# Joining context products and grouped attention, weighing by pairs, packing expert weights, and rewriting relative attention

**Profiler page.** How to read it: one execution, slowest core, us unless ns; L and a number is a source line. 1 busy time by engine, 2 the same in 40 slices (tenths; PEclk the granted TensorE clock), 3 DMA queues, 4 the chain that set the end, 5 groups by cost and what they waited for, 6 DMA issues and landing times. The chain is left out here.

```text
span 1475.8 us, 30808 instructions
## 1 busy us (share of the span) xinstructions
PE 1320.0 (89%) x11981; PEld 931.1 (63%) x11981; DVE 935.6 (63%) x1899; ACT 848.8 (58%) x1555; POOL 119.9 (8%) x167
## 2 busy tenths in 40 slices
PE   6999997899999965699999996899999999996688
PEld 5888884455555434367666764577777777774578
DVE  6455446679999426555655563788888888872520
ACT  4545543567778852245443441488888888884332
POOL 2000003000000003201111011000000000000100
PEclk9999996779999985799999997799999999997789
DMA  3999985204050023623342407689899999939131
GB/s 112 290 286 303 295 258 144 45 1 67 12 100 2 2 96 113 273 86 121 138 168 95 161 0 294 236 329 366 329 370 333 345 351 343 354 107 313 58 127 48
DMA packets 93055, 275.67 MB, mean 187 GB/s; under 512 B 10044, under 2 KB 62144, under 8 KB 88672
## 3 DMA queue, kind: packets, MB, share of 16 engines
q1 hardware_dynamic: 92928, 273.92, 54.5%
HBM read 228.80 MB, written 45.09 MB: 186 GB/s over the span
## 5 line engine op out<-in xcount | busy, mean ns | idle before, releaser
L678 ACT ACTIVATE gqa_probT<-banks 128x512 f32<-128x512 f32 (+1 forms) x400 | 213.8, 586 | 82.8 <-PE banks L621 82.4
L2158 ACT ACTIVATE biased_scores<-biased_scores,biased_neg_max 128x896 f32<-128x896 f32 x224 | 234.2, 1046 | 24.3 <-DVE biased_neg_max L2195 24.3
L2189 DVE CUSTOM_DVE_ANT_0 biased_scores<-banks,biased_scores 128x896 f32<-128x896 f32 x224 | 243.4, 1089 | 0.4 <-issue 0.4
L688 DVE TENSOR_REDUCE gqa_chunk_max<-banks 128x1 f32<-128x1024 f32 (+2 forms) x186 | 213.6, 1160 | 45.0 <-PE banks L594 41.1
L2110 PE MATMUL banks<-ident,biased_scores 128*128 128x128 f32 x1568 | 222.2, 282 | 0.3
L2110 PEld LDWEIGHTS banks<-ident,biased_scores 128*128 128x128 f32 x1568 | 168.4, 141 | 57.1 <-issue 51.8
L2165 ACT COPY biased_probT<-banks 128x512 f32<-128x512 f32 x224 | 131.2, 586 | 64.6 <-PE banks L2110 64.5
L2124 PE MATMUL banks<-biased_probT,biased_wq_then_v 128*32 128x128 f32 x3136 | 142.7, 280 | 0.0
L638 PE MATMUL banks<-gqa_probT,gqa_v 128*32 128x256 f32 x1568 | 136.8, 416 | 0.4 <-ACT gqa_kept L669 0.2
L2202 DVE COPY biased_probT<-banks 128x384 f32<-128x384 f32 x224 | 123.9, 553 | 15.7 <-PE banks L2110 15.7
L594 PE MATMUL banks<-gqa_keys,gqa_qa 48*128 48x512 f32 (+2 forms) x372 | 98.4, 529 | 14.9 <-PEq L63 5.9
(11 more groups left out here) (329 smaller groups left out, 1731.2 us busy)
## 6 DMA issues: line engine op xcount, KB each, us to landing
biased_scores<-in_bias SPq DMA_DIRECT2D x112, 896.0 KB, 6.8
keys_scratch<-keys_out SPq DMA_DIRECT2D x140, 224.0 KB, 3.7
biased_keys<-keys_scratch SPq DMA_DIRECT2D x16, 1568.0 KB, 9.4
loc_wqkv<-in_loc_Wqkv SPq DMA_DIRECT2D x6, 3072.0 KB, 10.2
biased_scores<-in_moe_W SPq DMA_DIRECT2D x13, 1024.0 KB, 7.5
ctx_tile<-in_ctxT SPq DMA_DIRECT2D x14, 896.0 KB, 6.4
values_scratch<-_then_weights_then_v_raw SPq DMA_DIRECT2D x7, 1792.0 KB, 8.5
_then_weights_then_v_raw<-values_scratch SPq DMA_DIRECT2D x16, 784.0 KB, 9.0
```

Of the source, the lines that this page charges most:

```text
L678: act.activation(probT[n % PT][:, :, :].rearrange("p b s -> p (b s)")[:, 0:wide], c.bank(4 + n % RING)[:, 0:wide], ACT.Exp).then_inc(exped, 1)
L688: dve.tensor_reduce(chunk_max[h % 2][:, r, ch:ch + 1], pair[slot["scan", i] % 2][:, :, 0:wide], AX_XY, ALU.max).then_inc(a_maxed, 1)
L2158: act.activation(region(e), region(e), ACT.Exp, bias=neg_max[h % 2][:, 0:1]).then_inc(exped, 1)
L2189: dve.tensor_tensor_reduce(part, c.ps[:, first:first + 2, 0:HALF_RUN], part, 1.0, LOWEST, ALU.add, ALU.max, unit_max[h % 2][:, n:n + 1]).t ...
```

**Old kernel.**

| What | Value |
|---|---|
| time, median of 3 runs | 1476.89 us (1472.97 to 1479.92) |
| profiled execution, its own time / its span | 1477.53 / 1475.8 us |
| TensorE / VectorE / ScalarE busy | 1320.0 / 935.6 / 848.8 us |
| mean granted clock | 0.928 |
| last context product / first scan of the grouped stage | 229 / 235.16 us |
| one step of the grouped stage, clock 1.0 / 0.5 | 1.25 / 2.16 us |
| relative attention, first to last instruction | 541.8 to 596.9 us |
| biased attention, its first scores / its end | 912.5 to 1346.2 us |
| two units of biased attention | 3.58 us |
| issue of 7 expert loads by SyncE, from 1336.41 | 17.68 us |

**Reference program.**

```python
x = x + xattn0(layernorm(x), ctx)          # grouped: 16 query heads, 4 key heads, 12544 context rows
x = x + attn0(layernorm(x))                # relative attention, 128 rows, 16 heads of 16
x = x + local0(layernorm(x))               # 6 layers
x = x + xattn1(layernorm(x), ctx, bias)    # 16 heads, bias 16 x 128 x 12544, then feed-forward
x = x + recurrence1(layernorm(x))
x = x + experts1(layernorm(x))             # 8 experts, top 2

def attn0(x):
    Q, K, V = x @ W_q + b_q, x @ W_k + b_k, x @ W_v + b_v       # then split by heads
    idx = clip(k - q, -2, 2) + 2
    scores = (Q·K + Q·rel_k_table[idx]) / 4
    attn = softmax(where(k <= q, scores, -1e9))
    out = attn @ V + sum_k attn[q, k] * rel_v_table[idx[q, k]]
    return out @ W_o + b_o
```

**Change tried.** The two stages `context_products` and `shared_attention` become one block, with SBUF shared by offsets (tiles of the first phase become buffers of the second). The first keys of a chunk are stored as soon as two units of it are made, the first two heads' last scans are done within the last chunk, and the loads of the second group's keys wait for 3 scans apiece instead of 5. In the biased attention the products with the values are made for two units at once, from a ring of four buffers instead of two, and the wait for the set values is gone from TensorE's start. The expert weights are packed on the host so that each partition has one contiguous row. Relative attention: the projections place each head in 32 rows (16 of them zero), so that four heads' score products use four row tiles of TensorE; the mask is accumulated in PSUM by a product; keys at distance 0 and 1 are handled apart with the table's differences, and far keys take the table's first row into their bias.

```diff
@@ context_products, shared_attention -> context_and_shared_attention
+            def store_first_keys(i, par):
+                sp.wait_ge(k_low, KU * (2 * i + par) + 2)
...
+                store_first_keys(i, par)
+                if ch == n_chunks - 1:
+                    load_pieces(i)
                 store_keys(i, par)
...
+            sp.wait_ge(next_ones_set, 1)
+            for g in range(1, GH):
+                free, free_at, pace = (b_made, SINGLES * GRP // SET * (g - 1), PACE) if g >= 2 else (a_made, 1, 3)
...
+                if ch + 1 == n_chunks:
+                    act.wait_ge(ctx_low, n_chunks)
+                    act.activation(probT[0][:, 0, 0:1], c.eps[:, 0:1], ACT.Exp)
...
-    HEADSTART = len(FIRST) + 4
+    HEADSTART = 4
@@ relative_attention, TensorE
             for i, n in enumerate("qk"):
-                for m in range(KT):
+                for m in range(4):
                     for k in range(KT):
...
+            for j in range(4):
+                pe.matmul(c.bank(j)[:, :], ident_r[:, :], mask_r[:, :, :].rearrange("s j k -> s (j k)"), start=True, stop=False)
...
+            for m in range(4):
+                for j in range(4):
+                    rows = slice(HEAD_ROWS * j, HEAD_ROWS * j + HD)
+                    mm = pe.matmul(c.bank(j)[:, m * S:(m + 1) * S], qT[rows, m, :], kT[rows, m, 1:1 + S], start=False, stop=(m == 3))
@@ relative_attention, VectorE (cut)
-            chain(band_term(0, sc))
-            chain(band_term(1, t))
-            chain(dve.tensor_tensor(sc[:, :, :], sc[:, :, :], t[:, :, :], ALU.add))
-            chain(dve.tensor_tensor(sc[:, :, :], sc[:, :, :], t2[:, :, :], ALU.add))
-            dve.tensor_tensor(sc[:, :, :], c.ps[:, 0:4, :].rearrange("p b (h s) -> p (b h) s", s=S), sc[:, :, :], ALU.add).then_inc(rel_added, 1)
-            chain(dve.tensor_reduce(mx[:, :], sc[:, :, :], AX_X, ALU.max, negate=True))
+            chain(dve.tensor_reduce(tops[:, 2, :], c.ps[:, 0:4, :].rearrange("s j (m k) -> s (j m) k", k=S), AX_X, ALU.max))
+            for j, bank, made in ((1, 6, 1), (0, 4, 2)):
+                chain(dve.tensor_tensor(by_tile(near_k[:, :, :]), head_rows(c.bank(bank)), ..., ALU.add))
+                chain(dve.tensor_tensor(by_tile(near[:, :, :]), head_rows(c.bank(5)), by_tile(near_k[:, :, :]), ALU.mult))
+                chain(dve.reduce_sum(tops[:, j, :], near[:, :, :], AX_X))
@@ biased_attention
+    RING = 4
-            pe.wait_ge(v_set, 4)
             for e in range(ALL):
                 if e % 2 == 0 and e + A_LEAD < ALL:
                     scores(e + A_LEAD)
                 turn(e)
-                if e > 0:
-                    weigh(e - 1)
-                if e % UNITS == 1 and e > UNITS:
+                if e % 2 == 0 and e > 0:
+                    weigh_two(e - 2)
+                if e % UNITS == 2 and e > UNITS:
                     fold(e // UNITS - 1)
@@ experts
-    sp.dma_start(c.moe_w[n % TILES_KEPT].rearrange("p (k n) -> p k n", n=EF if n % 2 == 0 else D), tiled(w)).then_inc(c.moe_in[n % TILES_KEPT], 16)
+    sp.dma_start(c.moe_w[n % TILES_KEPT], w).then_inc(c.moe_in[n % TILES_KEPT], 16)
```

More of the change, by code:

```diff
@@ L224, in context_products, with scans_before, begins, lowered_after @@
     pairs = n_chunks // 2
-    NB = T // 2 // P
-    VN = KVA
+    HT = T // 2
+    NB = HT // P
+    WIDE = 512
+    NCH = -(-HT // WIDE)
+    UNITS = [(h, ch, r, ch * WIDE, min(WIDE, HT - ch * WIDE)) for h in range(1, SETS) for ch in range(NCH) for r in range(SET)]
+    AU, SCANS = NCH * SET, len(UNITS)
+    STEPS = -(-NB // 2)
+    SINGLES = 2 * STEPS
+    HEADSTART = 4
+    FOLD_AT = 2
+    TURNED = 3
+    PT = 8
+    def scans_before(t):
+        return min(SCANS, HEADSTART + -(-t * AU // STEPS))
+    def begins(t):
+        return range(scans_before(t), scans_before(t + 1))
+    def lowered_after(i):
+        return i // AU if i % AU == 0 else SETS - 1 if i == SCANS - 1 else None
+    def folded_at(t):
+        return t // STEPS - 1 if t % STEPS == FOLD_AT and t > STEPS else None
+    slot, taken = {}, 0
+    for t in range(-1, SETS * STEPS):
+        if t >= 0 and folded_at(t) is not None:
+            slot["fold", folded_at(t)] = taken
+            taken += 1
+        for i in (range(HEADSTART) if t < 0 else begins(t)):
+            slot["scan", i] = taken
+            taken += 1
+            if lowered_after(i) is not None:
+                slot["lower", lowered_after(i)] = taken
+                taken += 1
+    slot["fold", SETS - 1] = taken
     with ExitStack() as ctx:
@@ new lines, in context_and_shared_attention @@
+        qb = [w_space[:, i * SETW:(i + 1) * SETW] for i in range(2)]
+        kept = [c.weights_space[:, 2 * NB * VW + i * SETW:2 * NB * VW + (i + 1) * SETW] for i in range(2)]
+        chunk_max = [c.first_max, sb("gqa_chunk_max1", [S, SET, NCH])]
+        inv = sb("gqa_inv", [S, SET])
+        v_raw = c.gqa_v_raw
+        keys_in = [sem("keys_in0"), sem("keys_in1")]
+        next_ones_set = sem("next_ones_set")
+        v_set, v_placed = sem("v_set"), sem("v_placed")
+        a_made, a_maxed = sem("a_made"), sem("a_maxed")
@@ L238, in context_products, with blocks @@
+        neg_ready, m_made = sem("neg_ready"), sem("m_made")
+        b_made, exped, weighed = sem("b_made"), sem("exped"), sem("weighed")
+        acc_kept, fold_made, inverted = sem("acc_kept"), sem("fold_made"), sem("inverted")
+        pair = [c.ps[:, 0:2, :], c.ps[:, 2:4, :]]
+        acc = c.bank(7)[:, 0:SETW]
+        def blocks(m):
+            return range(2 * m, min(2 * m + 2, NB))
         products = ((0, 0), (0, 1), (1, 0))
@@ L322, in _ @@
             pool.memset(c.gqa_neg[:, :, :], 0.0).then_inc(neg_filled, 1)
-            pool.memset(c.gqa_keys[0][:, :].bitcast(F32), 1.0).then_inc(ones_set, 1)
+            pool.memset(c.gqa_keys[:, :].bitcast(F32), 1.0).then_inc(ones_set, 1)
+            pool.wait_ge(q_low, 2 * GH)
+            pool.wait_ge(w_low, 2)
+            for g in range(2):
+                pool.memset(gv[g][:, :, HD:VW], 0.0).then_inc(v_set, 1)
+                pool.wait_ge(v_set, 2 * g + 1)
+                pool.memset(gv[g][:, :, HD:VM], 1.0).then_inc(v_set, 1)
             for ch, i, par in chunks():
@@ L327, in _ @@
                                  vals[:, 0:NKV, par * BLK:(par + 1) * BLK, :]).then_inc(v1_kept, 1)
+            for g in range(2):
+                pool.wait_ge(v1_kept, n_chunks)
+                pool.tensor_copy(gv[g][:, :, 0:HD], v_raw[:, g, :, :]).then_inc(v_placed, 1)
+            pool.wait_ge(v_made, BLK * n_chunks)
+            pool.memset(gkeys[1].bitcast(F32), 1.0).then_inc(next_ones_set, 1)
+            for g in range(2, GH):
+                pool.wait_ge(weighed, STEPS * GRP // SET * (g - 1))
+                pool.tensor_copy(gv[g % 2][:, :, 0:HD], v_raw[:, g, :, :]).then_inc(v_placed, 1)
         @block.tensor
@@ L353, in bank_free, with first @@
                     pe.wait_ge(v_kept, BLK * old_ch + old - KU + 1)
-            def scan(n, i, half, r):
+            def first(n, i, half, r):
                 if n % len(SLOTS) == 0:
@@ L364, in scan @@
                     mm = pe.matmul(scan_banks[:, side, :], c.qa[lo:lo + ROWS, 0, r * S:(r + 1) * S],
-                                   c.gqa_keys[0][lo:lo + ROWS, i * CH + half * HC:i * CH + (half + 1) * HC], start=True, stop=True)
+                                   c.gqa_keys[lo:lo + ROWS, i * CH + half * HC:i * CH + (half + 1) * HC], start=True, stop=True)
                 mm.then_inc(scanned, 1)
@@ L376, in _ @@
                     mm.then_inc(k_made, 1)
+                    for s in scans_after_keys(ch, u):
+                        first(*s)
                 for b in range(BLK):
@@ L384, in _, with scan @@
                     for s in scans_in(i, par, b):
-                        scan(*s)
+                        first(*s)
+            def scan(i):
+                h, ch, r, at, wide = UNITS[i]
+                g, head = h * SET // GRP, h * SET % GRP + r
+                n = slot["scan", i]
+                if i % AU == 0 and h * SET % GRP == 0:
+                    pe.wait_ge(keys_in[g % 2], 96 * (g // 2 if g % 2 == 0 else g // 2 + 1))
+                if n >= 2:
+                    pe.wait_ge(a_maxed, n - 1)
+                for side in range(2):
+                    lo = SIDE * side
+                    mm = pe.matmul(pair[n % 2][:, side, 0:wide], c.qa[lo:lo + ROWS, g, head * S:(head + 1) * S],
+                                   gkeys[g % 2][lo:lo + ROWS, at:at + wide], start=True, stop=True)
+                mm.then_inc(a_made, 1)
+                if lowered_after(i) is not None:
+                    lower(lowered_after(i))
@@ new lines, in lower, with turned_scores @@
+            def lower(h):
+                n = slot["lower", h]
+                pe.wait_ge(neg_ready, h + 1)
+                if n >= 2:
+                    pe.wait_ge(a_maxed, n - 1)
+                for r in range(SET):
```

(151 more changed lines are left out.)

499 lines of the change are left out of this document (173 added, 326 removed).

**Effect.** The edit saved 4.3% of the run time.

The changed kernel takes 1414.72 us (median of 10 runs, 1408.35 to 1431.27), the kernel before 1478.09 us (10 runs beside it). The ratio is 0.9572, with a 95% interval of 0.9533 to 0.9611: 63 us, or 4.3%, faster. Ratios are formed from the fast runs alone, so they can differ a little from the quotient of the medians. The profiled execution took 1418.39 us, its span is 1416.7 us, against 1475.8.

What follows compares the result with a forecast made beforehand. The prediction took the span as a chain of stages, four of them changed; the savings 30 + 19 + 20 + 8 = 77 us gave 1400 us, between 1376 and 1426, with 0.96 for faster by over 0.5%.

Steps and rivals of the forecast that it cites:

- four terms: Savings forecast for four stages: joined context products and grouped attention 30 us, relative attention 19, biased attention 20, packed experts 8.
- the joint of the first two blocks: Context products merged with grouped attention: earlier exponentials 8 us, key stall 5, 13 slow steps 12, held clock 5; sum 30.
- Pairs save one switch each: Biased attention: each pair saves one 0.17 us switch from turning to weighing, 112 x 0.17 = 19 us, counted as 15.
- The forecast way to a slower kernel: Biased attention: pairs wait 0.7 us more for ScalarE's copy, 78 us, clock gains lost, about 1510 us; slower given 0.02.
- the exponentials should begin near 237 (8 us): Grouped attention: merged, with key loads paced by 3 scans, the first exponential moves from 244.92 to near 237, saving 8 us.
- save up to 9 us more if the clock holds there; I count 5: Slow half-clock steps behind the joint, 2.16 us instead of 1.25, save up to 9 us if the clock holds; 5 counted.
- The other half of that term: Grouped attention: the 4.28 us wait for the next group's keys goes (5 us), and with it 13 slow steps (12 us).

**Why the prediction came near, and which step missed.**

Forecast were 1400 us (1376 to 1426), from four terms; measured were 1414.72 us, ratio 0.957 (0.953 to 0.961). Three of the four terms hold within 4 us, and one was much too large. Between the two profiles 59.1 us went instead of 77: the joint of the first two blocks gave 20 us less than forecast, relative attention 3 more and biased attention 3 less, which cancel, and the stages at the end gave 1.9 us that nobody had forecast. The time lies in the range because the range was wide enough for the miss at the joint.

The main cause of the gain is the rewrite of relative attention, the largest single part of it; the 25.0 us of biased attention come from three changes, told below. The stage of relative attention went from 56.1 to 33.8 us, 22.3 us of the 59.1; put into the old kernel alone it took 33.0 us, and the whole kernel 0.979 (0.969 to 0.989) of its time. Forecast were 19 us. Of the eight passes over 128x2048 ahead of the exponentials one is left, 2.29 us long; ScalarE's wait for the row maximum fell from 28.94 to 15.29 us. Of the 22.3 us, 12.8 went ahead of the first exponential and 9.5 behind it, where four more passes over 128x2048 are gone. The term was 3 us too small.

Biased attention was to give 15 us by weighing two units at once and 5 us by a start without a wait. It gave 13.5 us between its first scores and its last unit, and 3.3 us at its start; alone in the old kernel these two measured 0.990 (0.986 to 0.995), about 14 us, and 16.5 us in the stage. The step "Pairs save one switch each", 0.17 us apiece, holds: the most frequent pair went from 3.58 to 3.44 us, the mean one from 3.66 to 3.50. The Trainium skill, TensorEngine Tiling (Array Packing), Key Properties, states that a change of the tiling mode drains TensorE; by that rule a row of products in one mode should be as long as possible. The trace agrees: the weight loads pause for 0.17 us at a change from whole-array turning to the four column tiles, and a pair with one such change less is 0.14 us shorter. The forecast way to a slower kernel, 0.7 us of waiting in every pair, did not come: TensorE waited 3.5 us for ScalarE's copies in the whole stage, and not 78. The DMA engines went from 0.93 to 0.95 busy and held no one up. The wait at the start was worth 3.3 us and not 5, because 2.3 us of it belong to the meeting of the engines between two blocks.

The packed expert weights were to free 8 us at the end of biased attention. From the last unit's end to the feed-forward block, with the output projection between them, went 13.4 us before and 5.2 after, which is 8.2. SyncE's last seven weight loads took 11.66 us of issuing instead of 17.68, and TensorE's wait there fell from 9.30 to 1.52 us. The packing was only seen with the other parts; with the unpacked loads and all else of that stage changed, the wait was still 8.37 us.

The step that failed is the joint: "the exponentials should begin near 237 (8 us)" and "save up to 9 us more if the clock holds there; I count 5". The 13 us of these two became a loss of 5.6: the exponentials began 1.6 us earlier, and the first 21 steps behind them took 41.3 us instead of 34.1. The other half of that term, 17 us for the key stall of 4.28 us and 13 slow steps behind it, held: the next 13 steps took 18.6 us instead of 34.6. With 0.5 us lost behind them, the joined blocks gave 9.9 us instead of 30. What happened at the joint:

- The exponentials began at 243.30 us. The last chunk now holds eight scans and became longer: TensorE waited 3.12 us in it for key pieces whose loads stood behind the long key stores, and ran at half clock for 3.4 us behind that. With these loads put ahead of the stores the exponentials began at 236.41 us, as forecast, but the time did not fall (ratio 0.985, 0.976 to 0.994, against 0.984 without).
- The clock did not hold. Merging the blocks removed the idle 5.9 us of TensorE, but left a stretch from 238 to 245 us in which it works 4.58 of 7 us, waiting for VectorE's maxima of 1.2 us each. The granted clock fell from 1.00 to 0.50 in it, at 241 us, and stayed there until about 279 us, 16 steps of 2.16 us; the kernel before had 8 such steps behind its first exponential. With 16 otherwise useless products put into that stretch, in the changed kernel, the clock stayed at 1.00, the first 21 steps took 27.2 us, and relative attention began 12.6 us earlier. The Trainium skill, TensorE: Matmul & The Clock Gate, Part 1, describes the half clock as the default state that activity releases; the fall agrees with it, but the return came at very different times here, as below.

The forecast took the slow steps to hang on the idle gaps alone. They hang on a light stretch as well: in all three profiles of the joined blocks without these products the clock fell in it, and in both with them it did not. How long the slow stretch lasts differs from one execution to the next: 37 us in the profile of the changed kernel, 14 us in that of the old kernel with nothing but the joined blocks changed. Relative attention therefore began at 541.8, 542.0 and 534.4 us in three profiles of the old stages, at 531.9 and 521.8 us in two of the joined ones, and at 517.0 and 519.3 us in two with the products. The clock is thus the larger part of the 20 us missing in the profile; even with the clock held, the joined blocks of the changed kernel gave 22.5 us and not 30. In the median nothing of this can be told: with the products 1413.65 us, without them 1414.72. How much of the missing 15 us of the forecast is the clock in a typical run is therefore not settled.

**What to carry to other kernels.**

Joining two blocks saves the meeting of the engines, but it need not save the clock: look at what TensorE does in the first microseconds behind the joint, and if it waits there on another engine's short passes, count the slow steps behind it. Where a large stage is bound by TensorE and it changes between tile shapes, try longer rows in one shape: here they paid 0.14 us in each of 112 pairs. In a small stage on the path count the whole-width passes first: here each took 2.0 to 5.7 us of a stage of 56.

**What the runs showed of the hardware.**

- The length of a half-clock stretch is not fixed by the code. The same code had it from 241 to 279 us in one execution and to about 255 us in another, with TensorE busy for 10.00 us of the window from 245 to 255 in both; a step takes 2.16 us at half and 1.25 us at full clock, so that alone moved the end by 10 us. A difference of less than that between two profiles of this kernel says nothing of the code where a half-clock stretch lies in it.
- In the changed kernel the clock fell in a stretch in which TensorE was busy for 4.58 of 7 us and had no idle gap of over 1 us; with products put into it, 6.76 of 7 us, the clock stayed at 1.00.
- The DMA engines moved 359 GB/s at a busy share of 0.95, from HBM in blocks of 784 KB and larger, over windows of 50 us, without any wait showing on the engines that they feed.
